# Zeros from GpSimd instead of transfers, the third table's magnitudes further back, and the row maximum a slot later

## The chip, the cores and the metric

The kernel runs on 8 cores of one Trainium2 chip, as one program. Each core takes 256 of 2048 samples; the cores don't exchange anything. The metric is the device time of the slowest core, in microseconds (us), the median of several executions.

## The reference

A recommendation model: a small network over dense inputs, 26 tables of which 20 rows per sample are summed, the products of all pairs of the 27 vectors, and a second network.

```python
x = _mlp(dense_x, bot, sigmoid_last=False)                  # 13 -> 512 -> 256 -> 64
pooled = jax.vmap(lambda tab, ix: jnp.take(tab, ix, axis=0).sum(axis=1))(tables, indices)   # 26 tables of 12500 x 64
Tcat = jnp.concatenate([x[:, None, :], jnp.transpose(pooled, (1, 0, 2))], axis=1)
Z = jnp.einsum('bim,bjm->bij', Tcat, Tcat)
R = jnp.concatenate([x, Z[:, li, lj]], axis=1)              # lower triangle of the 27 x 27 products
return _mlp(R, top, sigmoid_last=True)                      # 415 -> 512 -> 256 -> 1
```

## The kernel before

Four of the 26 tables are read by gathering rows with GpSimd's indirect transfers (`gather_bag`). The other 22 are "counted": how often a sample draws a row is counted by a product of one-hot matrices, and then the whole table is multiplied by the counts. This is the main loop: `for t in range(C)`, 22 periods, one for each table, of 9 slots (`UNITS`) each. Every engine has its own written order of the same loop, and semaphores tie them together. In period t the counts of table t+1 are made and the sums of table t are formed.

- **DVE** builds the one-hot matrices in pairs of units (`onehot_pair`, L904 and L912), splits each table into a high and a low f16 part (`make_hi` L945, `make_lo` L954, four pieces `PIECES` of 28, 28, 28 and 14 row groups), and handles the scale of the table: `max_rows` (L923) takes the maximum over the magnitudes of the four pieces in each partition, `max_all`, `take_exp` and `make_scale` finish it. It also adds a table's two parts into `newest` (L966).
- **PE** counts one unit (`count_unit`, L547, ten matmuls), spreads the row maxima over all partitions (`spread_max`, L574), sums eleven row groups of the table (`sum_rows`, L561) and, in ten of the periods, multiplies four columns of vectors with all others (`grams`, L603).
- **ACT** unpacks each unit's counts from PSUM to int32 (`unpack_unit`, L711), takes the magnitudes of the pieces of a table two periods ahead (`sum_abs`, L720), makes one of the high parts (L727), takes the low sums (`take_lo`, L736) and copies vectors into `slots` (`set_slots`, L761; `slot_dense`, L798).
- **SP** loads the tables piece by piece into `raw_first` (even tables) and `raw_last` (odd tables) (`load_chunk`, L415). A piece of table t is loaded when the low part of that piece of table t-2 is made (`lo_done`).

A unit of counts is held in one of two PSUM buffers, so PE may count unit n only after ACT has unpacked unit n-2. DVE builds one-hot matrices three slots ahead, in a ring of three pairs.

Where things stand in the loop is set by numbers. `abs_slot` says after which unpack a piece's magnitudes follow; in period 0, where tables 1 and 2 are both open, it is `first_abs_slot` (table, piece). `ROWMAX_SLOT` is the slot in which DVE makes `max_rows` for table t+2; `SPREAD_SLOT`, 9, is slot 0 of the next period, in which PE spreads it right after its count; `TOP_SLOT` is 10. Within a slot of DVE the order is: steps of the maximum, then the one-hot pair, then the high and low parts. `max_rows` waits for all magnitudes of its table (`bound_act`). For table 1 the steps are earlier (`early_slot`).

`slots` (one group of 32 columns per sample, 16 KB in each partition) and half of `newest` must be zero before vectors are written into them. Before, GpSimd writes zeros into one tile of 128 x 512, and SP copies it out by six transfers between the loads of table 3 (L437); `slot_dense`, in period 2, slot 5, waits for all of them.

Of the kernel before, what the change touches and what calls it, by code (L numbers as in the profile page):

```python
# [87 lines left out]
def build_program(T, ROWS, D, B, L, NBOT, NTOP):  # L88
# [66 lines left out]
    def sem(name):  # L155
        return ctx.enter_context(nc.semaphore(name))
# [4 lines left out]
    with ctx:  # L161
# [7 lines left out]
        zeros_made = sem("zeros_made")  # L169
# [50 lines left out]
        zeros = sb(ctx, "zeros", [P, BANK])  # L220
# [104 lines left out]
        first_abs_slot = {0: (1, 2), 1: (1, 3), 3: (2, 0), 4: (2, 1), 5: (2, 2), 6: (2, 3)}  # L325
        DENSE_PERIOD, DENSE_SLOT = 2, 5

        ROWMAX_SLOT, SPREAD_SLOT, TOP_SLOT, EXP_SLOT, SCALE_SLOT = 7, UNITS, UNITS + 1, UNITS + 1, UNITS + 2
# [78 lines left out]
        with nc.Block() as block:  # L407

            @block.sync
            def _(sp):  # L410
# [25 lines left out]
                def zero(dst):  # L436
                    sp.dma_start(dst, zeros[0:dst.shape[0], :].rearrange("p (a x) -> p a x", a=1).to_broadcast(  # L437
                        [dst.shape[0], dst.shape[1], BANK])).then_inc(slots_zeroed, 16)

                slot_blocks = slots[:, :, :].rearrange("p s k -> p (s k)").rearrange("p (a x) -> p a x", x=BANK)  # L440
                blocks = P * QUAD // BANK // NP
                sp.wait_ge(zeros_made, 1)
                for q in range(NP):
                    load_chunk(3, q)
                    zero(slot_blocks[:, q * blocks:(q + 1) * blocks, :])
                    if q < TILES:
                        zero(newest[q * D:(q + 1) * D, TILES - 1 - q, :, :, :].rearrange(
                            "p s k i -> p (s k i)").rearrange("p (a x) -> p a x", x=BANK))
# [35 lines left out]
            def _(pool):  # L484
# [42 lines left out]
                nc.gpsimd.memset(zeros[:, :], 0.0).then_inc(zeros_made, 1)  # L527
                pool.wait_ge(consts_ready, CONSTS)
                pool.sem_inc(pool_waited, 1)
# [177 lines left out]
            def _(act):  # L707
# [85 lines left out]
                def slot_dense():  # L793

                    act.wait_ge(slots_zeroed, 16 * (NP + TILES))
                    act.wait_ge(bot_act, len(bot_steps))
                    for h in range(TILES):
                        last = nc.scalar.copy(slots[h * D:(h + 1) * D, :, 0].rearrange("p (x k) -> p k x", k=4),  # L798
                                              feats[0:D, 0, h * P:(h + 1) * P].rearrange("p (k x) -> p k x", k=4))
                    last.then_inc(dense_kept, 1)  # L800
# [314 lines left out]
```

## Time and profile before

| | us |
|---|---|
| median of three runs | 474.56 (473.16 to 475.55) |
| the profiled execution | 473.54 |
| its slowest core (4), first to last instruction | 472.0 |
| its fastest core (6) | 466.4 |
| busy on core 4: DVE / ACT / PE | 424.6 / 420.3 / 419.3 |

In the rows below, times are us from the start of the core's span unless a column says otherwise, all of core 4. A row of a timeline is one or several instructions of a kind; in brackets stands how long the engine was idle just before and what ended that. "raw_last" and "raw_first" are the two buffers of tables. Slot 0 of the periods 1, 2 and 3 begins on PE just before its spreads at 53.16, 74.95 and 92.39 us.

### The profile page before, as it was taken

What the parts mean: (1) busy time and instruction counts of PE and PEld (TensorE: products, weight loads), DVE (VectorE), ACT (ScalarE), POOL (GpSimd) and SP (SyncE); (2) the same over time, 40 slices, a digit from 0 to 9 for tenths busy, and PEclk for the clock granted to TensorE, in tenths of its full rate; (3) what the DMA queues carried; (4) which work ended last, traced back from release to release, by engine and by line L of the source; (5) the groups of instructions that cost most, each with busy time, mean ns of one, the idle gap of its engine ahead of it and who ended that gap; (6) DMA issues with size and microseconds to landing.
All of it is one profiled execution on the core that took longest, in us unless ns stands there. A gap on an engine that the chain in (4) does not pass through costs nothing.

```text
span 472.0 us, 11966 instructions; the slowest of 8 cores (466.4 to 472.0 us)
## 1 busy us (share of the span) xinstructions
PE 419.3 (89%) x4604; PEld 323.2 (68%) x4604; DVE 424.6 (90%) x630; ACT 420.3 (89%) x495; POOL 314.8 (67%) x174
## 2 busy tenths in 40 slices
PE   1886969899989889998899979999888999899996
PEld 1554647578866667876778657786656877567895
DVE  6799898999999999999999999899999899999232
ACT  3896979999999999999999999999999999996134
POOL 3005777677888878568888888878868746785000
PEclk9987998999999999999999998999998999999999
DMA  7786797675676765667757667577676674817000
GB/s 196 258 277 205 202 330 219 157 211 165 203 214 178 209 171 156 209 160 218 211 171 208 182 162 222 139 212 194 153 210 168 190 210 109 213 13 215 2 1 1
DMA packets 41909, 84.06 MB, mean 178 GB/s; under 512 B 28142, under 2 KB 28271, under 8 KB 41724
## 3 DMA queue, kind: packets, MB, share of 16 engines
q1 hardware_dynamic: 22396, 78.03, 51.3%
q0 software_dynamic: 19456, 5.25, 11.4%
q8 instruction: 37, 0.61, 0.5%
q14 instruction: 20, 0.16, 0.1%
HBM read 80.06 MB, written 0.59 MB: 171 GB/s over the span
## 4 chain that ended last, share of the span: by engine, by line
PE 42%; ACT 31%; issue 16%; DMA 5%; DVE 4%; SPq 1%; ACTq 0%; DVEq 0%
PE ps L561 25%; ACT absolute L720 13%; ACT counts L711 10%; PE ps L547 7%; PE ps L603 6%; DMA raw_first<-counted 3%; ACT parts L727 3%; DMA raw_last<-counted 2%; ACT staging L771 2%; PE ps L623 2%; ACT slots L761 2%; DVE feats L398 1%; ACT lo_part L736 1%; PE ps L615 1%; DVE parts L954 1%
## 5 line engine op out<-in xcount | busy, mean ns | idle before, releaser
L500 POOL DMA_INDIRECT rows<-table,look x160 | 311.1, 1945 | 116.2 <-issue 71.8
L561 PE MATMUL ps<-counts,parts 128*128 128x256 fp8e3 x2156 | 285.2, 280 | 0.2 <-ACT counts L711 0.2
L711 ACT CAST counts<-ps 128x990 int32<-128x990 f32 (+1 forms) x198 | 219.9, 1138 | 12.8 <-PE ps L547 11.3
L561 PEld LDWEIGHTS ps<-counts,parts 128*128 128x128 f16 x2156 | 196.7, 97 | 50.6 <-ACT counts L711 0.4
L547 PE MATMUL ps<-onehot_c,onehot_p 60*128 60x99 bf16 x1892 | 81.3, 213 | 32.1 <-ACT counts L711 19.9
L547 PEld LDWEIGHTS ps<-onehot_c,onehot_p 60*128 60x128 bf16 x1892 | 50.9, 97 | 66.3 <-ACT counts L711 34.3
L954 DVE SCALAR_TENSOR_TENSOR parts<-raw_last,coef,parts 128x1792 f16<-128x1792 f32 (+1 forms) x44 | 81.1, 1846 | 1.1 <-ACT parts L727 0.7
L954 DVE SCALAR_TENSOR_TENSOR parts<-raw_first,coef,parts 128x1792 f16<-128x1792 f32 (+1 forms) x44 | 81.3, 1848 | 0.8 <-ACT parts L727 0.4
L904 DVE TENSOR_TENSOR onehot_p<-iota_by_lane,place 128x1280 bf16<-128x1280 bf16 (+1 forms) x110 | 81.3, 739 | 0.7
L720 ACT ACTIVATE absolute<-raw_first 128x1792 bf16<-128x1792 f32 (+1 forms) x43 | 64.9, 1509 | 7.3 <-DMA raw_first<-counted 7.1
L720 ACT ACTIVATE absolute<-raw_last 128x1792 bf16<-128x1792 f32 (+1 forms) x43 | 64.9, 1509 | 3.1 <-DMA raw_last<-counted 2.8
L912 DVE TENSOR_TENSOR onehot_c<-column_c,weighted_s 128x990 bf16<-128x990 bf16 (+1 forms) x110 | 66.8, 607 | 0.0
L603 PEld LDWEIGHTS ps<-newest,slots 128*128 128x128 f32 x320 | 42.1, 194 | 12.4 <-issue 11.1
L603 PE MATMUL ps<-newest,slots 128*128 128x32 f32 (+1 forms) x320 | 42.6, 259 | 8.7 <-ACT slots L761 7.4
L945 DVE TENSOR_SCALAR parts<-raw_last,coef 128x1792 f16<-128x1792 f32 (+1 forms) x33 | 32.9, 997 | 0.1
L945 DVE TENSOR_SCALAR parts<-raw_first,coef 128x1792 f16<-128x1792 f32 (+1 forms) x33 | 32.7, 992 | 0.2
L966 DVE SCALAR_TENSOR_TENSOR newest<-ps,coef,lo_part 64x128 f32<-64x128 f32 x44 | 19.6, 444 | 7.1 <-ACT lo_part L736 6.4
L891 DVE TENSOR_TENSOR column_c<-iota_by_lane,place 128x1452 bf16<-128x1452 bf16 x22 | 20.2, 919 | 2.1
L727 ACT ACTIVATE parts<-raw_first,coef 128x1792 f16<-128x1792 f32 x11 | 19.7, 1790 | 0.0
L727 ACT ACTIVATE parts<-raw_last,coef 128x1792 f16<-128x1792 f32 x11 | 19.7, 1788 | 0.0
L574 PE MATMUL ps<-ident,bound 128*128 128x128 f32 x44 | 11.0, 332 | 5.5 <-DVE bound L923 5.5
L398 DVE COPY feats<-ps 32x32 f32<-32x32 f32 x32 | 6.8, 214 | 9.9 <-PE ps L615 9.4
(61 smaller groups left out, 183.4 us busy)
## 6 DMA issues: line engine op xcount, KB each, us to landing
raw_first<-counted SPq DMA_DIRECT2D x33, 896.0 KB
raw_last<-counted SPq DMA_DIRECT2D x33, 896.0 KB
raw_first<-counted SPq DMA_DIRECT2D x11, 448.0 KB
raw_last<-counted SPq DMA_DIRECT2D x11, 448.0 KB
rows<-table,look POOLq DMA_INDIRECT x160
slots<-zeros SPq DMA_DIRECT2D x4, 512.0 KB
wt<-w_top SPq DMA_DIRECT2D x1, 1792.0 KB, 8.6
bottom_cols<-bottom_rest SPq DMA_DIRECT2D x1, 579.5 KB
```

What stands on the lines that cost most here:

```text
L500: nc.gpsimd.indirect_dma_start(rows[:, n % RING, l % SUMS, :], None, tables[n // TILES], bass.IndirectOffsetOnAxis(ap=look[:, n, l:l + 1]. ...
L547: last = nc.tensor.matmul(unit_ps[n % 2][:, h, x * HC:(x + 1) * HC], onehot_p[own, r, sub, :, lane], onehot_c[own, r, sub, :, :, lane].rea ...
L561: mm = nc.tensor.matmul(acc[t % 2][:, 0:B], parts[:, j, :], count_bytes[t % 2][:, j % COLS, 0:B, j // COLS], start=(j == 0), stop=(j == SP ...
L603: last = nc.tensor.matmul(banks[gram_bank][:, i * w:(i + 1) * w], slots[:, 4 * x:4 * x + 4, :].rearrange("p k s -> p (k s)"), newest[:, :, ...
L711: nc.scalar.copy(counts[t % 2][:, :, u * UG * GS:(u * UG + g) * GS].rearrange("p c (g h s) -> p h g c s", h=HALVES, s=HS), unit_ps[n % 2][ ...
L720: nc.scalar.activation(absolute[:, 0:PIECES[q], :], raws[t % 2][:, chunk(q), :], ACT.Abs, accum_out=bound[:, t, q:q + 1])._wait_ge(chunk_l ...
L727: hi = nc.scalar.activation(parts[:, chunk(q), 0:D], raws[t % 2][:, chunk(q), :], ACT.Copy, scale=coef[:, t, 0:1])
L891: tt(column_c[:, :, :, :], numbers, by_lane(1, COLS), ALU.is_equal).then_inc(weighted, 1)
L904: places = tt(onehot_p[:, n % RINGP, 0:s1 - s0, :, :], numbers, at, ALU.is_equal)
L912: tt(onehot_c[:, n % RINGP, 0:s1 - s0, :, :, :], cols, mask, ALU.mult).then_inc(onehots_ready, 1)
L945: hi = ts(parts[:, chunk(q), 0:D], raws[t % 2][:, chunk(q), :], coef[:, t, 0:1], None, ALU.mult)
L954: nc.vector.scalar_tensor_tensor(parts[:, chunk(q), D:2 * D], raws[t % 2][:, chunk(q), :], coef[:, t, 0:1], parts[:, chunk(q), 0:D], ALU.m ...
```

## The change

There are three edits. The zero tile and its six transfers go, and GpSimd clears `slots` and two halves of `newest` by memsets of its own, before its first gather. In period 0 the last three pieces of table 2 (the third table) have their magnitudes taken after units 6, 7 and 8 instead of 4, 5 and 6. `ROWMAX_SLOT` is 8 instead of 7.

```diff
-        first_abs_slot = {0: (1, 2), 1: (1, 3), 3: (2, 0), 4: (2, 1), 5: (2, 2), 6: (2, 3)}
+        first_abs_slot = {0: (1, 2), 1: (1, 3), 3: (2, 0), 6: (2, 1), 7: (2, 2), 8: (2, 3)}
...
-        ROWMAX_SLOT, SPREAD_SLOT, TOP_SLOT, EXP_SLOT, SCALE_SLOT = 7, UNITS, UNITS + 1, UNITS + 1, UNITS + 2
+        ROWMAX_SLOT, SPREAD_SLOT, TOP_SLOT, EXP_SLOT, SCALE_SLOT = 8, UNITS, UNITS + 1, UNITS + 1, UNITS + 2
...
-                sp.wait_ge(zeros_made, 1)
                 for q in range(NP):
                     load_chunk(3, q)
-                    zero(slot_blocks[:, q * blocks:(q + 1) * blocks, :])
-                    if q < TILES:
-                        zero(newest[q * D:(q + 1) * D, TILES - 1 - q, :, :, :].rearrange(
-                            "p s k i -> p (s k i)").rearrange("p (a x) -> p a x", x=BANK))
...
-                nc.gpsimd.memset(zeros[:, :], 0.0).then_inc(zeros_made, 1)
+
                 pool.wait_ge(consts_ready, CONSTS)
+                nc.gpsimd.memset(slots[:, :, :], 0.0).then_inc(slots_zeroed, 1)
+                for h in range(TILES):
+                    pool.wait_ge(slots_zeroed, 1 + h)
+                    nc.gpsimd.memset(newest[h * D:(h + 1) * D, TILES - 1 - h, :, :, :], 0.0).then_inc(slots_zeroed, 1)
+                pool.wait_ge(slots_zeroed, 1 + TILES)
                 pool.sem_inc(pool_waited, 1)
...
-                    act.wait_ge(slots_zeroed, 16 * (NP + TILES))
+                    act.wait_ge(slots_zeroed, 1 + TILES)
```

The order on ACT in period 0, from the first magnitude of table 2 (in `raw_first`) to the first unpack of period 1, before ("CAST counts" is the unpack of a unit, "128x2x3x33x3" the last and smaller unit, "ACTIVATE parts" the high part):

```order
L720 ACTIVATE absolute,bound<-raw_first 128x1792 [waits bound_act,chunk_loaded0_0]
L711 CAST counts1<-ps 128x2x5x33x3 [waits unit_counted]
L720 ACTIVATE absolute,bound<-raw_first 128x1792 [waits bound_act,chunk_loaded0_1]
L711 CAST counts1<-ps 128x2x5x33x3 [waits unit_counted]
L720 ACTIVATE absolute,bound<-raw_first 128x1792 [waits bound_act,chunk_loaded0_2]
L711 CAST counts1<-ps 128x2x5x33x3 [waits unit_counted]
L720 ACTIVATE absolute,bound<-raw_first 128x896 [waits bound_act,chunk_loaded0_3]
L711 CAST counts1<-ps 128x2x5x33x3 [waits unit_counted]
L711 CAST counts1<-ps 128x2x3x33x3 [waits unit_counted]
L727 ACTIVATE parts<-raw_last,coef 128x28x64 [waits scale_ready,chunk_summed]
L711 CAST counts0<-ps 128x2x5x33x3 [waits unit_counted]
```

and now (the lines of the changed file are 8 lower):

```order
L712 ACTIVATE absolute,bound<-raw_first 128x1792 [waits bound_act,chunk_loaded0_0]
L703 CAST counts1<-ps 128x2x5x33x3 [waits unit_counted] x3
L712 ACTIVATE absolute,bound<-raw_first 128x1792 [waits bound_act,chunk_loaded0_1]
L703 CAST counts1<-ps 128x2x5x33x3 [waits unit_counted]
L712 ACTIVATE absolute,bound<-raw_first 128x1792 [waits bound_act,chunk_loaded0_2]
L703 CAST counts1<-ps 128x2x3x33x3 [waits unit_counted]
L719 ACTIVATE parts<-raw_last,coef 128x28x64 [waits scale_ready,chunk_summed]
L712 ACTIVATE absolute,bound<-raw_first 128x896 [waits bound_act,chunk_loaded0_3]
L703 CAST counts0<-ps 128x2x5x33x3 [waits unit_counted]
```

Three unpacks now stand in a row, and the half-size magnitude of table 2 stands behind the last unpack and the high part.

On DVE, at the end of period 0 and of every later one (slots 6 to 8), before:

```order
L904 TENSOR_TENSOR onehot_p<-iota_by_lane,place 128x1280
L912 TENSOR_TENSOR onehot_c<-column_c,weighted_s 128x990
L923 TENSOR_REDUCE bound<-bound 128x1
L954 SCALAR_TENSOR_TENSOR parts<-raw_last,coef,parts 128x28x64
L904 TENSOR_TENSOR onehot_p<-iota_by_lane,place 128x1280
```

and now:

```order
L896 TENSOR_TENSOR onehot_p<-iota_by_lane,place 128x1280
L904 TENSOR_TENSOR onehot_c<-column_c,weighted_s 128x990
L946 SCALAR_TENSOR_TENSOR parts<-raw_last,coef,parts 128x28x64
L915 TENSOR_REDUCE bound<-bound 128x1
L896 TENSOR_TENSOR onehot_p<-iota_by_lane,place 128x1280
```

The row maximum ("bound<-bound") and the low part of the table's second piece have changed places.

## Rows read from the trace of the kernel before

**Rows 1.** The page: DVE's busy us (share of the span); the chain by engine.
```profile
PE 419.3 (89%) x4604; PEld 323.2 (68%) x4604; DVE 424.6 (90%) x630; ACT 420.3 (89%) x495; POOL 314.8 (67%) x174
...
PE 42%; ACT 31%; issue 16%; DMA 5%; DVE 4%; SPq 1%; ACTq 0%; DVEq 0%
```

**Rows 2.** The cores: span of each and its mean granted clock.
```profile
core 4: 472.0 us, clock 0.978
...
core 6: 466.4 us, clock 0.993
```

**Rows 3.** Timeline of ACT: start, us, line, what, how often, idle before.
```profile
44.00 1.17 ACT L711 CAST counts<-ps 128x990 int32<-128x990 f32 x1 [4.34 <-PE ps L547]
...
50.53 0.94 ACT L720 ACTIVATE absolute<-raw_first 128x896 bf16<-128x896 f32 x1
...
51.47 1.82 ACT L711 CAST counts<-ps 128x990 int32<-128x990 f32 x2
53.16 1.79 ACT L727 ACTIVATE parts<-raw_last,coef 128x1792 f16<-128x1792 f32 x1
...
61.13 1.70 ACT L720 ACTIVATE absolute<-raw_last 128x1792 bf16<-128x1792 f32 x1 [0.66 <-DMA raw_last<-counted]
...
67.17 1.70 ACT L720 ACTIVATE absolute<-raw_last 128x1792 bf16<-128x1792 f32 x1 [2.13 <-DMA raw_last<-counted]
```

**Rows 4.** Timeline of DVE, same columns, head and first periods.
```profile
13.75 2.02 DVE L915 TENSOR_REDUCE bound<-raw_first 128x1 f32<-128x1792 f32 x1 [1.96 <-DMA raw_first<-counted]
...
40.01 0.15 DVE L923 TENSOR_REDUCE bound<-bound 128x1 f32<-128x5 f32 x1
...
51.60 0.16 DVE L923 TENSOR_REDUCE bound<-bound 128x1 f32<-128x5 f32 x1 [2.27 <-ACT absolute L720]
...
53.66 0.82 DVE L904 TENSOR_TENSOR onehot_p<-iota_by_lane,place 128x1280 bf16<-128x1280 bf16 x1
...
72.00 0.16 DVE L923 TENSOR_REDUCE bound<-bound 128x1 f32<-128x5 f32 x1 [1.84 <-ACT absolute L720]
...
90.96 0.16 DVE L923 TENSOR_REDUCE bound<-bound 128x1 f32<-128x5 f32 x1 [0.38 <-ACT absolute L720]
```

**Rows 5.** The chain of waits, in order of time: start, us, what.
```profile
57.73 9.41 DMA raw_last<-counted
```

**Rows 6.** Engines from 45 to 66 us; last three: granted clock, DMA share, GB/s.
```profile
45.00:66.00 21.00, 18.77 (x224) 13.38 (x222) 18.60 (x26) 19.32 (x22) 15.60 (x8) 0.98 0.80 217
```

**Rows 7.** Timeline of GpSimd: two memsets of the head.
```profile
4.09 0.22 POOL L521 MEMSET ident<- 128x128 f32 x1
...
4.89 0.52 POOL L527 MEMSET zeros<- 128x512 f32 x1
```

**Rows 8.** Timeline of PE: counts (L547) and spreads (L574) of periods 0 and 1.
```profile
40.31 0.77 PE L574 MATMUL ps<-ident,bound 128*128 128x128 f32 x2 [4.48 <-DVE bound L923]
...
46.18 0.41 PE L547 MATMUL ps<-onehot_c,onehot_p 60*128 60x99 bf16 x10
...
51.31 0.32 PE L547 MATMUL ps<-onehot_c,onehot_p 60*128 60x99 bf16 x6
...
53.16 0.49 PE L574 MATMUL ps<-ident,bound 128*128 128x128 f32 x2
```

**Rows 9.** Timeline of PE: spreads, and the first products of vectors (L603).
```profile
112.30 0.49 PE L574 MATMUL ps<-ident,bound 128*128 128x128 f32 x2
...
166.57 0.49 PE L574 MATMUL ps<-ident,bound 128*128 128x128 f32 x2
...
169.49 0.60 PE L603 MATMUL ps<-newest,slots 128*128 128x32 f32 x4 [1.18 <-ACT slots L761]
```

**Rows 10.** Timeline of DVE: the one-hot pair with which slot 8 began.
```profile
112.02 0.82 DVE L904 TENSOR_TENSOR onehot_p<-iota_by_lane,place 128x1280 bf16<-128x1280 bf16 x1
...
168.06 0.81 DVE L904 TENSOR_TENSOR onehot_p<-iota_by_lane,place 128x1280 bf16<-128x1280 bf16 x1
```

**Rows 11.** The waits, whole span: who waited for whom, us, times, longest.
```profile
DVE bound L923 <- ACT absolute L720: 7.3, 7, 2.3
```

More of the change, by code:

```diff
@@ L168, in build_program @@
         consts_ready = sem("consts_ready")
-        zeros_made = sem("zeros_made")
         slots_zeroed = sem("slots_zeroed")
@@ L218, in build_program @@
         bt2 = top_cols[0:1, TOP_COLS - 1:TOP_COLS]
-        zeros = sb(ctx, "zeros", [P, BANK])
         slots = sb(ctx, "slots", [P, P, QUAD])
@@ L434, in _ @@
                     load_chunk(2, q)
[L436 to L441, printed above, removed]
-                sp.wait_ge(zeros_made, 1)
                 for q in range(NP):
                     load_chunk(3, q)
-                    zero(slot_blocks[:, q * blocks:(q + 1) * blocks, :])
-                    if q < TILES:
-                        zero(newest[q * D:(q + 1) * D, TILES - 1 - q, :, :, :].rearrange(
-                            "p s k i -> p (s k i)").rearrange("p (a x) -> p a x", x=BANK))
                 def keep_products(stage):
```

## The prediction

> **What bounds the kernel now.** I read the page first, then the per-core view, then the chain of waits, and then the timelines of ACT, DVE and PE side by side in the first four periods. There is no single bound: DVE is busy 90% of the span, ACT and PE 89%, and the chain runs by time through PE (42%) and ACT (31%), and DVE has 4% of it [rows 1]. A period is one table, nine slots. From the row maximum at 72.00 us to that at 90.96 us it lasts 18.96 us, in which DVE has a gap of only 0.38 us [rows 4]; the three engines run close together, and a delay of one is soon a delay of all. The slowest core is core 4 (472.0 us), the fastest core 6 (466.4 us) [rows 2]. The profiled execution took 473.54 us; the median of the three runs is 1.02 us above it.
>
> What is not steady is the head. In period 1 ACT waits twice for pieces of table 3, 0.66 and 2.13 us [rows 3]; DVE waits for ACT at the row maximum (L923) 2.27 us in period 0, 1.84 us in period 1 and 0.38 us in period 2 [rows 4]. These waits are what the change is near.
>
> **Part 1, the zeros.** Six transfers go from the SP queue, 4 x 512 KB and 2 x 256 KB, 2.5 MB. They stand between the loads of table 3. The load of its third piece leaves at 57.73 us, lies on the chain for 9.41 us [rows 5] and ends ACT's wait at 67.17 us [rows 3]. At the 217 GB/s that the core moved there [rows 6], a piece of 896 KB alone takes about 4.2 us. Without the zeros that piece lands about 5 us earlier and both ACT waits (2.79 us in sum) go.
>
> What is added is three GpSimd memsets. A memset of 128 elements took 0.22 us and one of 512 took 0.52 us [rows 7], so 0.3 us for 384 elements, 0.78 ns each. 4096 elements: 0.22 + 3968 x 0.78 ns = 3.3 us; the two of 1024 elements, 0.92 us each; sum 5.2 us. The other end is proportional to the whole row of 512: 8 x 0.52 + 2 x 1.04 = 6.2 us. They begin at about 4.9 us and end by 10 to 11 us. GpSimd's next work are the gathers, which need row numbers that are loaded behind table 1, and ACT wants the zeroed tile only in period 2. I cost them at nothing. If they slowed DVE while they run, DVE has 1.96 us to give before it starts the piece at 13.75 us [rows 4].
>
> The Trainium skill, page "SBUF — State Buffer", section "Who interferes with whom", says that GpSimd and a VectorE instruction in a two-port mode lock each other out for a whole instruction, while a VectorE instruction with two inputs contends only with a GpSimd instruction that reads. By that rule the one-hot builds of the head are safe from a memset and only a scalar-operand instruction caught behind the long one would wait, at most its 3.3 us; no row before shows a memset of that length.
>
> **Part 2, the third table's magnitudes.** This is where I expect the loss. In before, ACT fills the gaps in which PE counts units of table 1 with magnitudes of table 2: unit 4 at 44.00, a magnitude, unit 5, a magnitude, unit 6, then the last (half-size) magnitude at 50.53, the last two units at 51.47 and the high part at 53.16 us [rows 3]. No magnitude there waits for a DMA. Now three units stand in a row after unit 4. PE delivers them at its own pace: the count of unit 5 starts at 46.18 us and takes 0.41, that of unit 8 starts at 51.31 us, so 1.71 us per unit [rows 8], because eleven sums stand between them. Start to start (a row less its overlap of 0.1 us with the next) a unit costs ACT 1.05 us, a magnitude 1.7, both last units 1.69 together, so the last 0.64, and the high part 1.68 us [rows 3]. So ACT: unit 4 until 45.05; idle until 46.6; unit 5 until 47.7; idle until 48.3; unit 6 until 49.4; magnitude until 51.1; unit 7 until 52.1; magnitude until 53.8; unit 8 until 54.5; high part until 56.15; and only then the last magnitude, until 57.1. ACT idles 2.2 us that it did not idle, and the last magnitude, which the row maximum of table 2 needs, starts 5.6 us later (56.15 against 50.53).
>
> DVE is at that point at 51.60 - 2.27 = 49.33 us [rows 4]. It now makes the low part first, until 51.3, and then waits for the magnitude: L923 came 1.07 us after its start (51.60 against 50.53), so it comes at 57.2 us. The one-hot pair behind it starts at 57.3 instead of 53.66: **DVE is 3.6 us late**. Queued behind this wait are that pair, the rest of table 1's parts and the loads that they release; PE waits for it too, since the spread of the maximum at 53.16 us becomes 57.4, after which PE runs at a lower clock for a while, as it did after the 4.48 us wait at 40.31 us (two matmuls of the spread 0.77 instead of 0.49 us [rows 8]).
>
> **Period 1.** From 53.66 to 72.00 - 1.84 = 70.16 us DVE had 16.5 us of work and no wait [rows 4]. So now 57.3 + 16.5 = 73.8, low part until 75.8, row maximum at once (ACT, whose DMA waits are gone, ends table 3's magnitudes near 73 us), next pair at 75.9 against 72.00 + 0.07 + 2.0 = 74.07: 1.8 us late. In period 2 the 0.38 us wait [rows 4] goes as well: **1.45 us late**, with hardly a gap to catch up in for a long while. ACT stands about where it stood: some 3 us late after PE's stall and low clock, less 2.79 us of DMA waits.
>
> **Part 3, the row maximum a slot later**, in every period. It takes L923 past a low part of 2.0 us. That is worth something only where DVE waited there. But PE now gets the maximum 0.15 us after slot 8 begins and starts 0.15 us after that (40.01 + 0.15, then 40.31 [rows 4, 8]), so spreading cannot start earlier than DVE's slot 8 + 0.30 us. I compare this in the stretches in which PE is on the chain. At the end of period 3 slot 8 began at 112.02 and PE spread at 112.30 [rows 9, 10]: with DVE 1.45 us late PE is at 113.77, 1.47 us late. At the end of period 6 slot 8 began at 168.06 and PE had spread at 166.57, ahead of it; to the end of its sums it was 1.74 us more, and PE waited 1.18 us for ACT's slots until 169.49 [rows 9, 10]. Now: 168.06 + 1.45 + 0.30 = 169.81, plus 1.74 = 171.55, against 169.49: **2.06 us late**. Of these 0.6 us are the reorder's own price, the rest is carried from the head. At the other places where PE is ahead like this its waits for ACT are as long as the lead or longer. From 170 us on PE and ACT hand the chain to each other without slack, so 2.06 us stay to the end. That DVE's waits at L923 in the second half go brings nothing: DVE is not on the chain there.
>
> **Sum.** DMA waits gone, but under a later DVE: 0. Head +1.45, later maximum +0.6: +2.05. Against the profiled execution 475.6 us; against the median, 474.56 + 2.05 = 476.6 us, +0.43%. A core without the DMA wait (core 6) keeps the whole 3.6 us and comes to 466.4 + 3.6 + 0.6 = 470.6, still below core 4 at 474.05.
>
> **Rivals.** *The relief wins.* If the lag of DVE doesn't reach PE and ACT, what remains is the lost wait for DMA. For it: the chain of before goes through the 9.41 us transfer [rows 5], and DVE has hardly a share of it. Against it: ACT's idle time between 45 and 48 us follows from PE's pace alone. It decides if the last magnitude of table 2 ends before 53.7 us. Gain between 1.84 us (DVE's wait in period 1) and 4.11 us (with the 2.27 us of period 0, which the low part put ahead of the row maximum would fill); in the middle 3.0: 474.56 - 3.0 = 471.6 us. *The two cancel.* At L923 DVE waits 7.3 us for magnitudes in all [rows 11], of which the three of [rows 4] are 4.5; the rest shows slack later on. If PE and ACT hold their old times until then, the lag is swallowed: 474.6 us. Against it is the margin of nothing at 112 us. *More than the lag.* PE's new waits could lower its clock in more places, as the one before 40.31 did [rows 8]. A slot of 1.71 us at half the clock is up to 1.7 us longer, and in a stretch that PE bounds nothing covers it. Two more falls, or the whole 3.6 us on a core that also has them: 479.5 us. *The change does not do what it says*: the loads are late for another reason and the DMA waits stay; then ACT too is behind in period 1, by 2.8 us, 477.5 us; it stands in the range. The memsets as a brake on DVE would have to cost more than 1.96 us to be seen; small.
>
> **Chances.** Forecast 0.52, relief wins 0.22, cancel 0.11, more than the lag or waits that stay 0.15. A measurement of this kernel tells a change of about 0.5% (2.4 us) from none. The forecast stands close below this bound, and its spread (+1 to +4, since the slowest core may be another) lies half beyond it: slower by over 0.5% 0.26 + 0.14 = 0.40; within 0.5% 0.26 + 0.11 + 0.05 (of the relief) + 0.01 = 0.43; faster 0.17. The range reaches to the middle of the relief and to the 479.5: 471.5 to 479.5. The likeliest case alone holds 475.5 to 478.5.
>
> **What would show it.** In ACT's timeline: three units with gaps before two of them at 45 to 49 us, and the half-size magnitude of table 2 starting at 56 us. DVE's row maximum near 57.2 us after a wait of about 5.9 us, and none in period 1. PE's spread of that maximum at 57.4 us. No wait for raw_last by ACT in period 1. From then on DVE 1.5 us late on core 4, 3.6 us on core 6. In period 6 PE spreading right behind DVE's slot 8. It would be wrong if that magnitude starts before 52 us, or if PE at 112 us stands where it stood.

## The result, and the profile after

| | before | after |
|---|---|---|
| median, 20 runs of each | 473.73 us (471.26 to 494.87) | 475.2 us (474.23 to 481.48) |
| ratio | | 1.0049 (95% interval 1.0031 to 1.0068) |
| slowest core of the profiled execution | core 4, 472.0 us | core 5, 472.8 us |
| median core of the dies | 468.0 / 467.6 us | 470.3 / 470.2 us |
| core 6, the fastest of both | 466.4 us | 468.6 us |

The kernel became slower by 0.5% (the ratio leaves out two disturbed executions, 494.87 us before and 481.48 us after; the two medians alone differ by 1.47 us, 0.3%). The slowest core of the profiled execution has lost little, the middle of the cores 2.5 us. The per-core view of after, for the rows that stood before in [rows 2]:

```profile
core 4: 470.4 us, clock 0.982
core 5: 472.8 us, clock 0.978
core 6: 468.6 us, clock 0.985
```

Core 4 alone came out 1.6 us shorter, with a higher granted clock than before (0.982 against 0.978); one execution of one core is a poor measure of 2 us. From here on single rows show the mechanism, and sizes are means over all cores.

The page of after (core 5), against [rows 1]:

```profile
PE 421.2 (89%) x4604; PEld 325.4 (69%) x4604; DVE 425.8 (90%) x630; ACT 421.6 (89%) x495; POOL 329.8 (70%) x176
...
PE 36%; DVE 26%; issue 18%; ACT 16%; DMA 2%; SPq 0%; DVEq 0%; ACTq 0%
```

The three engines do the same work (GpSimd's 15 us more are the memsets, 5.5 us, and gathers, 321 us on this core against 311 on core 4 before). The chain shows what moved: DVE's share went from 4% to 26%, ACT's from 31% to 16%, DMA's from 5% to 2%.

The timeline of ACT on core 4, from unit 4 of period 0 on (columns as in [rows 3]; `ACTIVATE absolute` is a magnitude, `ACTIVATE parts` the high part):

```profile
44.00 1.20 ACT L703 CAST counts<-ps 128x990 int32<-128x990 f32 x1 [4.54 <-PE ps L539]
45.88 1.20 ACT L703 CAST counts<-ps 128x990 int32<-128x990 f32 x1 [0.67 <-PE ps L539]
47.58 1.19 ACT L703 CAST counts<-ps 128x990 int32<-128x990 f32 x1 [0.51 <-PE ps L539]
48.64 1.70 ACT L712 ACTIVATE absolute<-raw_first 128x1792 bf16<-128x1792 f32 x1
...
53.67 1.79 ACT L719 ACTIVATE parts<-raw_last,coef 128x1792 f16<-128x1792 f32 x1
55.36 0.95 ACT L712 ACTIVATE absolute<-raw_first 128x896 bf16<-128x896 f32 x1
...
63.82 1.70 ACT L712 ACTIVATE absolute<-raw_last 128x1792 bf16<-128x1792 f32 x1
...
67.61 1.70 ACT L712 ACTIVATE absolute<-raw_last 128x1792 bf16<-128x1792 f32 x1
```

ACT now idles before units 5 and 6, for nothing but PE's pace, and the half-size magnitude starts at 55.36 us; in [rows 3] it stood at 50.53. The two magnitudes of table 3 at the end wait for no transfer any more.

The timeline of DVE on the same core, row maxima (L915) and what stands beside them:

```profile
49.25 2.08 DVE L946 SCALAR_TENSOR_TENSOR parts<-raw_last,coef,parts 128x1792 f16<-128x1792 f32 x1
56.43 0.16 DVE L915 TENSOR_REDUCE bound<-bound 128x1 f32<-128x5 f32 x1 [5.10 <-ACT absolute L712]
56.50 0.82 DVE L896 TENSOR_TENSOR onehot_p<-iota_by_lane,place 128x1280 bf16<-128x1280 bf16 x1
...
74.91 0.15 DVE L915 TENSOR_REDUCE bound<-bound 128x1 f32<-128x5 f32 x1
74.98 0.82 DVE L896 TENSOR_TENSOR onehot_p<-iota_by_lane,place 128x1280 bf16<-128x1280 bf16 x1
...
168.46 0.15 DVE L915 TENSOR_REDUCE bound<-bound 128x1 f32<-128x5 f32 x1
168.53 0.81 DVE L896 TENSOR_TENSOR onehot_p<-iota_by_lane,place 128x1280 bf16<-128x1280 bf16 x1
```

One wait of 5.10 us stands where [rows 4] have 2.27, and it is the only one that the row maximum still has for a magnitude (the second line below; in [rows 11] there were seven, 7.3 us). In its place PE's spread now waits for the row maximum 12 times, 19.7 us (the first line below), where before, on core 4, it waited 2 times and 5.5 us:

```profile
PE ps L566 <- DVE bound L915: 19.7, 12, 5.1
...
DVE bound L915 <- ACT absolute L712: 5.1, 1, 5.1
```

The timeline of PE, spreads (L566), sums (L553) and the products of vectors (L595) of after, core 4:

```profile
43.89 1.60 PE L553 MATMUL ps<-counts,parts 128*128 128x256 fp8e3 x11
45.42 0.41 PE L539 MATMUL ps<-onehot_c,onehot_p 60*128 60x99 bf16 x10
...
56.73 0.77 PE L566 MATMUL ps<-ident,bound 128*128 128x128 f32 x2 [4.25 <-DVE bound L915]
57.29 2.55 PE L553 MATMUL ps<-counts,parts 128*128 128x256 fp8e3 x11
...
168.86 0.46 PE L566 MATMUL ps<-ident,bound 128*128 128x128 f32 x2 [1.75 <-DVE bound L915]
169.16 1.42 PE L553 MATMUL ps<-counts,parts 128*128 128x256 fp8e3 x11
170.47 0.60 PE L595 MATMUL ps<-newest,slots 128*128 128x32 f32 x4
```

After its 4.25 us wait PE runs low for a while: the granted clock is 0.50 from 57 to 60 us (1.2 GHz, half of the full 2.4), and eleven sums take 2.55 us, against 1.42 later. At 168.86 the spread comes 0.33 us behind the start of DVE's slot 8 at 168.53, where in [rows 9] it ran ahead of it.

### The profile page after: what moved, and what is told of

The parts are those of the page before. It is cut to its first block, busy times and chain, and to the rows that moved or that the text cites. A ratio compares the mean times of both kernels' runs of the same rounds, so it can differ in the third digit from the quotient of the medians.

```text
span 472.8 us, 11964 instructions; the slowest of 8 cores (468.6 to 472.8 us)
## 1 busy us (share of the span) xinstructions
PE 421.2 (89%) x4604; PEld 325.4 (69%) x4604; DVE 425.8 (90%) x630; ACT 421.6 (89%) x495; POOL 329.8 (70%) x176
## 4 chain that ended last, share of the span: by engine, by line
PE 36%; DVE 26%; issue 18%; ACT 16%; DMA 2%; SPq 0%; DVEq 0%; ACTq 0%
PE ps L553 21%; DVE parts L946 8%; ACT absolute L712 6%; PE ps L539 5%; PE ps L595 5%; DVE onehot_c L904 5%; ACT counts L703 5%; DVE onehot_p L896 4%; DVE parts L937 3%; ACT parts L719 3%; DMA raw_first<-counted 2%; PE ps L615 2%; DVE newest L958 2%; DVE feats L396 1%; ACT staging L763 1%
## 5 line engine op out<-in xcount | busy, mean ns | idle before, releaser
L487 POOL DMA_INDIRECT rows<-table,look x160 | 321.1, 2007 | 101.5 <-issue 67.5
L553 PE MATMUL ps<-counts,parts 128*128 128x256 fp8e3 x2156 | 285.3, 280 | 0.0
L703 ACT CAST counts<-ps 128x990 int32<-128x990 f32 (+1 forms) x198 | 220.7, 1141 | 14.7 <-PE ps L539 13.7
L553 PEld LDWEIGHTS ps<-counts,parts 128*128 128x128 f16 x2156 | 196.8, 97 | 50.0
L595 PEld LDWEIGHTS ps<-newest,slots 128*128 128x128 f32 x320 | 43.0, 197 | 7.5 <-issue 6.0
L595 PE MATMUL ps<-newest,slots 128*128 128x32 f32 (+1 forms) x320 | 43.2, 261 | 4.1 <-ACT slots L753 2.9
L566 PE MATMUL ps<-ident,bound 128*128 128x128 f32 x44 | 11.0, 334 | 17.8 <-DVE bound L915 17.8
L566 PEld LDWEIGHTS ps<-ident,bound 128*128 128x128 f32 x44 | 6.9, 198 | 20.7 <-issue 19.9
L719 ACT ACTIVATE parts<-raw_last,coef 128x1792 f16<-128x1792 f32 x11 | 19.7, 1790 | 0.0
```

The source lines that it names most:

```text
L487: nc.gpsimd.indirect_dma_start(rows[:, n % RING, l % SUMS, :], None, tables[n // TILES], bass.IndirectOffsetOnAxis(ap=look[:, n, l:l + 1]. ...
L553: mm = nc.tensor.matmul(acc[t % 2][:, 0:B], parts[:, j, :], count_bytes[t % 2][:, j % COLS, 0:B, j // COLS], start=(j == 0), stop=(j == SP ...
L595: last = nc.tensor.matmul(banks[gram_bank][:, i * w:(i + 1) * w], slots[:, 4 * x:4 * x + 4, :].rearrange("p k s -> p (k s)"), newest[:, :, ...
L703: nc.scalar.copy(counts[t % 2][:, :, u * UG * GS:(u * UG + g) * GS].rearrange("p c (g h s) -> p h g c s", h=HALVES, s=HS), unit_ps[n % 2][ ...
L719: hi = nc.scalar.activation(parts[:, chunk(q), 0:D], raws[t % 2][:, chunk(q), :], ACT.Copy, scale=coef[:, t, 0:1])
```

## The experiments

All kernels below compute the whole output. Two theories stand against each other: the prediction's (the late magnitude makes DVE late, zeros and row maximum matter little), and the rival that the row maximum, in all 22 periods, carries the loss. The last three runs ask whether the same order can be pushed the other way, and what the row maximum costs in the steady periods. The runs below were made on three chips; each ratio is to runs of before on the same chip. "Lag" in this table is how much later than in before DVE comes through the row maximum of a table, counted from that of table 1, mean over eight cores of the profiled execution; where the row maximum stands in slot 8, the 2.00 us of the low part ahead of it are taken off. "Mean core" is the mean span of all cores in all executions that the ratio uses, 469.0 us for before, and has no interval; "clock" is the mean granted clock in them, as a share of 2.4 GHz.

| kernel | ratio to before (95%) | lag at table 2 / 4 / last | mean core, us | clock |
|---|---|---|---|---|
| before | 1 | 0 | 469.0 | 0.986 |
| whole change | 1.0049 (1.0031 to 1.0068) | +2.75 / +1.66 / +2.50 | 471.7 | 0.980 |
| zeros alone | 0.9978 (0.9953 to 1.0003) | +0.07 / -0.96 / -0.68 | 468.5 | 0.987 |
| magnitudes alone | 1.0086 (1.0062 to 1.0110) | +5.22 / +4.92 / +4.56 | 473.5 | 0.981 |
| row maximum alone | 0.9989 (0.9971 to 1.0007) | -1.87 / -0.76 / +0.45 | 469.3 | 0.985 |
| zeros, row maximum | 0.9963 (0.9944 to 0.9982) | -1.86 / -1.52 / +0.55 | 468.5 | 0.986 |
| zeros, magnitudes | 1.0063 (1.0038 to 1.0088) | +5.29 / +4.35 / +4.02 | 472.7 | 0.982 |
| magnitudes, row maximum | 1.0038 (1.0011 to 1.0064) | +3.10 / +1.98 / +2.95 | 471.5 | 0.981 |
| whole, magnitudes one unit back | 1.0001 (0.9972 to 1.0031) | +0.51 / -0.21 / +0.53 | 469.2 | 0.986 |
| zeros, row maximum late in period 0 only | 0.9953 (0.9928 to 0.9977) | -1.89 / -1.50 / -0.85 | 467.4 | 0.987 |
| the same, again | 0.9940 (0.9915 to 0.9965) | -1.89 / -1.55 / -0.94 | 467.1 | 0.988 |
| zeros, magnitudes earlier | 0.9915 (0.9882 to 0.9948) | -2.18 / -2.62 / -2.29 | 466.0 | 0.988 |

### Each edit alone

**Zeros alone**: the whole change with both order edits taken back.

```diff
-        first_abs_slot = {0: (1, 2), 1: (1, 3), 3: (2, 0), 6: (2, 1), 7: (2, 2), 8: (2, 3)}
+        first_abs_slot = {0: (1, 2), 1: (1, 3), 3: (2, 0), 4: (2, 1), 5: (2, 2), 6: (2, 3)}
...
-        ROWMAX_SLOT, SPREAD_SLOT, TOP_SLOT, EXP_SLOT, SCALE_SLOT = 8, UNITS, UNITS + 1, UNITS + 1, UNITS + 2
+        ROWMAX_SLOT, SPREAD_SLOT, TOP_SLOT, EXP_SLOT, SCALE_SLOT = 7, UNITS, UNITS + 1, UNITS + 1, UNITS + 2
```

> Only the zeros: GpSimd's memsets in place of the six transfers; magnitudes and row maximum where they were before. Theory (the loss is the order of the magnitudes, carried by DVE; the zeros cost nothing on GpSimd and cost before 1.8 to 2.8 us of waits): ACT's waits for raw_last in period 1 (0.66 and 2.13 us) and DVE's 1.84 us wait at L923 there are gone, DVE's 2.27 us wait in period 0 stays; 1.8 to 2.8 us faster than before, ratio 0.994 to 0.996. Rival (the transfers were hidden, since DVE and PE have their own pace): within 0.5 us of before, ratio 0.999 to 1.001. Rival (memsets slow DVE in the head): slower, with DVE's one-hot rows between 5 and 11 us longer than 0.82 and 0.67 us.

Measured: 472.51 us against 473.63, ratio 0.9978, whose interval just reaches 1. DVE's timeline, core 4:

```profile
52.28 0.16 DVE L915 TENSOR_REDUCE bound<-bound 128x1 f32<-128x5 f32 x1 [2.07 <-ACT absolute L712]
...
70.77 0.15 DVE L915 TENSOR_REDUCE bound<-bound 128x1 f32<-128x5 f32 x1
```

The wait of period 0 stays (2.07 us), that of period 1 (1.84 us in [rows 4]) is gone on every core: it came from the transfers, which had held up table 3. The gain is smaller than expected (1.8 to 2.8 us), about 1 us. Core 4 was a poor guide to its size: in before five of the eight cores had this wait, 0.88 to 2.10 us, and three had none. The mean over the eight is 0.96 us, and 0.96 us is the lead that DVE has at table 4.

**Magnitudes alone**: before, with the new `first_abs_slot`.

```diff
-        first_abs_slot = {0: (1, 2), 1: (1, 3), 3: (2, 0), 4: (2, 1), 5: (2, 2), 6: (2, 3)}
+        first_abs_slot = {0: (1, 2), 1: (1, 3), 3: (2, 0), 6: (2, 1), 7: (2, 2), 8: (2, 3)}
```

> Only the third table's magnitudes moved behind units 6, 7 and 8; zeros by DMA and the row maximum in slot 7 as before. Theory: the half-size magnitude of table 2 starts about 11 us after the unpack of unit 4 and DVE's L923 waits for it in slot 7, ahead of a low part, so DVE's next pair begins 57.2 + 2.1 = 59.3 instead of 53.7 us, 5.6 us late, and the load of table 3's second piece leaves as much later; 3.5 to 5.6 us slower than before, ratio 1.008 to 1.012, so slower than the whole change. Rival (the magnitudes' order is harmless, the loss comes from the later maximum in every period): within 0.5 us of before.

Measured: 477.77 us, ratio 1.0086, the worst of all. DVE, core 0:

```profile
56.78 0.16 DVE L923 TENSOR_REDUCE bound<-bound 128x1 f32<-128x5 f32 x1 [6.74 <-ACT absolute L720]
56.85 2.08 DVE L954 SCALAR_TENSOR_TENSOR parts<-raw_last,coef,parts 128x1792 f16<-128x1792 f32 x1
```

With the row maximum in slot 7 the wait is 6.74 us and the low part comes after it instead of filling it. The loss sits in this edit.

**Row maximum alone**: before, with `ROWMAX_SLOT` 8.

```diff
-        ROWMAX_SLOT, SPREAD_SLOT, TOP_SLOT, EXP_SLOT, SCALE_SLOT = 7, UNITS, UNITS + 1, UNITS + 1, UNITS + 2
+        ROWMAX_SLOT, SPREAD_SLOT, TOP_SLOT, EXP_SLOT, SCALE_SLOT = 8, UNITS, UNITS + 1, UNITS + 1, UNITS + 2
```

> Only the row maximum a slot later; zeros by DMA and magnitudes as before. Theory: in period 0 DVE makes the low part in the time in which it waited 2.27 us, so its next pair begins at about 51.7 instead of 53.7 us, and PE's spread behind slot 8 costs 0.6 us later; 0.5 to 1.5 us faster than before, ratio 0.997 to 0.999. Rival (PE's waits for the maximum in every period are the loss): 2 us slower than before, ratio 1.004, with PE waiting at L574 in ten or more periods.

Measured: 473.67 us, ratio 0.9989: no difference. PE's spread waits 8 to 11 times on the cores for 10.6 to 13.7 us in all, and the time stands where it stood. The rival is out, which asked for 1.004 (the interval ends at 1.0007): that many new waits of PE are not the loss. What they cost in the steady periods, if anything, a gain in period 0 makes up (lag -1.87 at table 2, +0.45 at the end); the last two runs below take that apart.

### Pairs

**Zeros and row maximum**, that is the whole change with the magnitudes as before.

```diff
-        first_abs_slot = {0: (1, 2), 1: (1, 3), 3: (2, 0), 6: (2, 1), 7: (2, 2), 8: (2, 3)}
+        first_abs_slot = {0: (1, 2), 1: (1, 3), 3: (2, 0), 4: (2, 1), 5: (2, 2), 6: (2, 3)}
```

> The whole change without the new order of the magnitudes: memsets and the later row maximum. Theory: both waits of DVE in the head (2.27 and 1.84 us) are filled, DVE is up to 4 us ahead at the end of period 1, of which 0.6 us go to PE's later spreads: 2 to 3.4 us faster than before, ratio 0.993 to 0.996, and 4 to 5.5 us faster than the whole change. Rival (the later maximum is the loss): as slow as the whole change, ratio 1.003 to 1.006.

Measured: 472.23 us, ratio 0.9963, at the weak end of what was expected: without the magnitude edit the change is a gain. DVE, core 0:

```profile
50.06 2.08 DVE L946 SCALAR_TENSOR_TENSOR parts<-raw_last,coef,parts 128x1792 f16<-128x1792 f32 x1
52.33 0.16 DVE L915 TENSOR_REDUCE bound<-bound 128x1 f32<-128x5 f32 x1 [0.18 <-ACT absolute L712]
...
55.70 2.08 DVE L946 SCALAR_TENSOR_TENSOR parts<-raw_last,coef,parts 128x1792 f16<-128x1792 f32 x1 [1.27 <-ACT parts L719]
```

The low part fills what with the zeros alone was a wait of 2.07 us (core 4), but DVE, now early, meets ACT's high part too soon and waits 1.27 us there.

**Zeros and magnitudes**, the whole change with the row maximum in slot 7.

```diff
-        ROWMAX_SLOT, SPREAD_SLOT, TOP_SLOT, EXP_SLOT, SCALE_SLOT = 8, UNITS, UNITS + 1, UNITS + 1, UNITS + 2
+        ROWMAX_SLOT, SPREAD_SLOT, TOP_SLOT, EXP_SLOT, SCALE_SLOT = 7, UNITS, UNITS + 1, UNITS + 1, UNITS + 2
```

> The whole change without the later row maximum: memsets and the new order of the magnitudes. Theory (the order of the magnitudes is the loss): DVE now waits at the row maximum ahead of the low part and not behind it, so its next pair begins 2.0 us later than in the whole change, of which 0.6 us come back since PE spreads earlier in every later period; ratio to before 1.006 to 1.008. Rival (the later row maximum is the loss): within 0.5 us of before, ratio 0.999 to 1.001.

Measured: 476.73 us, ratio 1.0063. Slot 8 of period 0 on core 5 of this kernel:

```profile
54.97 0.16 DVE L915 TENSOR_REDUCE bound<-bound 128x1 f32<-128x5 f32 x1 [6.74 <-ACT absolute L712]
...
57.04 0.82 DVE L896 TENSOR_TENSOR onehot_p<-iota_by_lane,place 128x1280 bf16<-128x1280 bf16 x1
```

In the chain of the whole change this one-hot starts at 55.28 us on that core. So beside the late magnitudes the later row maximum gives back 1.8 us on this core, and 2.5 us in the mean of the eight (lags +5.29 against +2.75).

**Magnitudes and row maximum**, the zeros as before: before with both lines of numbers changed.

```diff
-        first_abs_slot = {0: (1, 2), 1: (1, 3), 3: (2, 0), 4: (2, 1), 5: (2, 2), 6: (2, 3)}
+        first_abs_slot = {0: (1, 2), 1: (1, 3), 3: (2, 0), 6: (2, 1), 7: (2, 2), 8: (2, 3)}
...
-        ROWMAX_SLOT, SPREAD_SLOT, TOP_SLOT, EXP_SLOT, SCALE_SLOT = 7, UNITS, UNITS + 1, UNITS + 1, UNITS + 2
+        ROWMAX_SLOT, SPREAD_SLOT, TOP_SLOT, EXP_SLOT, SCALE_SLOT = 8, UNITS, UNITS + 1, UNITS + 1, UNITS + 2
```

> The whole change without the memsets: the zeros by DMA, the magnitudes in the new order, the row maximum a slot later. Theory: as the whole change, and ACT's waits for raw_last come back in period 1, behind a DVE that is late anyway; the zeros alone were worth 0.2%, so ratio to before 1.005 to 1.009. Rival (without a free DMA queue the new order costs much more, since it needs the loads of table 3 early): over 1.010.

Measured: 475.1 us, ratio 1.0038, below what was expected. The interval overlaps that of the whole change (1.0031 to 1.0068), and the mean core is 471.5 against 471.7 us: here the zeros' transfers cost nothing that the time shows, as the sum had it, and 0.3 to 0.45 us in the lags. ACT's waits for raw_last, which were expected back, did not come on any core.

That is not because DVE is late. With the magnitudes alone DVE is later still, and there ACT waits for raw_last on all eight cores, 1.9 to 4.7 us; taking the transfers away beside it (zeros and magnitudes) is worth about 0.5 us, in the lags from table 4 on and in the mean core against before on the same chip. What differs is when the load of table 3's second piece leaves, which waits for the low part of table 1's second piece. SP's timeline of core 4, in this kernel, in before and with the magnitudes alone:

```profile
50.83 0.34 SPq L415 DMA_DIRECT2D raw_last<-counted  x1
...
53.82 0.34 SPq L415 DMA_DIRECT2D raw_last<-counted  x1
...
60.23 0.34 SPq L415 DMA_DIRECT2D raw_last<-counted  x1
```

With the row maximum in slot 8 the low part stands ahead of DVE's long wait, so the load leaves 3 us sooner than before, while ACT, behind the late magnitude, needs it later. With the row maximum alone the load also leaves early (51.12 us), but ACT isn't late, and it still waits for raw_last on seven of eight cores.

### The order of the magnitudes, pushed both ways

**One unit back**: the whole change, with the last three pieces behind units 5, 6 and 7.

```diff
-        first_abs_slot = {0: (1, 2), 1: (1, 3), 3: (2, 0), 6: (2, 1), 7: (2, 2), 8: (2, 3)}
+        first_abs_slot = {0: (1, 2), 1: (1, 3), 3: (2, 0), 5: (2, 1), 6: (2, 2), 7: (2, 3)}
```

> The whole change, but the three magnitudes of table 2 behind units 5, 6 and 7 instead of 6, 7 and 8, one slot earlier; the half-size one then stands ahead of the last unit and the high part. Theory (what counts is when the last magnitude ends, against DVE's arrival at the row maximum near 51 us): it ends 2 to 3 us earlier than in the whole change, DVE waits 2 to 3 us instead of 4.8, and the time comes down by as much: ratio to before 0.998 to 1.001. Rival (it is the units in a row that PE needs or not): as the whole change, 1.004 to 1.006.

Measured: 473.47 us, ratio 1.0001. DVE, core 7:

```profile
54.85 0.16 DVE L915 TENSOR_REDUCE bound<-bound 128x1 f32<-128x5 f32 x1 [2.93 <-ACT absolute L712]
```

The wait is 1.86 to 3.00 us on the eight cores. Halfway in the order, halfway in the time: the ratios are 0.9963, 1.0001 and 1.0049 for magnitudes as before, one unit further back and two.

**Earlier**: zeros by memset, row maximum in slot 7, and all four pieces of table 2 one unit earlier than in before.

```diff
-        first_abs_slot = {0: (1, 2), 1: (1, 3), 3: (2, 0), 6: (2, 1), 7: (2, 2), 8: (2, 3)}
+        first_abs_slot = {0: (1, 2), 1: (1, 3), 2: (2, 0), 3: (2, 1), 4: (2, 2), 5: (2, 3)}
...
-        ROWMAX_SLOT, SPREAD_SLOT, TOP_SLOT, EXP_SLOT, SCALE_SLOT = 8, UNITS, UNITS + 1, UNITS + 1, UNITS + 2
+        ROWMAX_SLOT, SPREAD_SLOT, TOP_SLOT, EXP_SLOT, SCALE_SLOT = 7, UNITS, UNITS + 1, UNITS + 1, UNITS + 2
```

> Edit two turned round: memsets, row maximum in slot 7 as before, and the four magnitudes of table 2 behind units 2, 3, 4 and 5, one slot earlier than before, so that the second falls into the 4.3 us in which ACT waits for PE. Theory: the half-size magnitude ends at about 50 us, near DVE's arrival at L923 (49.3), so DVE's 2.3 us wait of period 0 shrinks to under 1 us and no later period pays; ratio to before 0.993 to 0.996, as good as the late row maximum for the third table alone. Rival (the third piece is not loaded so early, or the unpacks behind the magnitudes hold PE up): 0.997 to 1.000, with ACT waiting for raw_first near 44 us.

Measured: 469.56 us (468.81 to 471.26) against 473.46, ratio 0.9915. It beats both kernels, and the kernel below, run on the same chip (0.9940). It is a little better than expected (0.993 to 0.996), a range that the interval still reaches. ACT, core 3:

```profile
38.54 1.71 ACT L712 ACTIVATE absolute<-raw_first 128x1792 bf16<-128x1792 f32 x1
...
41.25 1.72 ACT L712 ACTIVATE absolute<-raw_first 128x1792 bf16<-128x1792 f32 x1
...
44.18 1.19 ACT L703 CAST counts<-ps 128x990 int32<-128x990 f32 x1 [1.12 <-PE ps L539]
...
47.97 0.95 ACT L712 ACTIVATE absolute<-raw_first 128x896 bf16<-128x896 f32 x1
```

and DVE on that core:

```profile
49.77 0.15 DVE L915 TENSOR_REDUCE bound<-bound 128x1 f32<-128x5 f32 x1
...
51.83 0.82 DVE L896 TENSOR_TENSOR onehot_p<-iota_by_lane,place 128x1280 bf16<-128x1280 bf16 x1
```

In [rows 3] ACT idled 4.34 us ahead of the unit at 44.00, while PE waited for table 1's row maximum; on core 3 of before it was 2.92 us. A magnitude stands in that gap now and 1.12 us is left of it. The last magnitude starts at 47.97 us, the row maximum waits for nothing on any core, and the lead of 2.2 us is still there in the last period (-2.29).

### The row maximum's price in the steady periods

**Late in period 0 only**: zeros by memset, magnitudes as before, slot 8 in period 0 and slot 7 in all others.

```diff
-        first_abs_slot = {0: (1, 2), 1: (1, 3), 3: (2, 0), 6: (2, 1), 7: (2, 2), 8: (2, 3)}
+        first_abs_slot = {0: (1, 2), 1: (1, 3), 3: (2, 0), 4: (2, 1), 5: (2, 2), 6: (2, 3)}
...
-            table = t + 2 if u == step else t + 1 if t > 0 and u + UNITS == step else C
+            slot = ROWMAX_SLOT - 1 if step == ROWMAX_SLOT and t > 0 else step
+            table = t + 2 if u == slot else t + 1 if t > 0 and u + UNITS == slot else C
```

> Memsets, magnitudes as before, and the row maximum a slot later for the third table alone (period 0); all later periods make it in slot 7. Theory (the later maximum helps in the head and costs in the steady periods by PE's wait for the spread): PE waits at the spread only in the head, and the kernel is 0.5 to 1.5 us faster than with the later maximum everywhere; ratio to before 0.993 to 0.996. Rival (PE's waits there are covered): the same as with it everywhere, 0.996 to 0.997.

> The same kernel as with the row maximum late for the third table alone, again, on the same chip as the run with the earlier magnitudes: ratio to before 0.993 to 0.997 if its 0.9953 was no accident of one chip.

Measured: 471.56 us (ratio 0.9953), and on another chip 471.01 us (0.9940). The spread's waits on core 4 are back to two:

```profile
PE ps L567 <- DVE bound L916: 5.1, 2, 3.6
```

and on core 4 of the pair with slot 8 throughout (zeros and row maximum) they are ten, beside waits of DVE itself for PE and for ACT:

```profile
PE ps L566 <- DVE bound L915: 12.7, 10, 4.5
...
DVE parts L937 <- PE ps L553: 5.2, 7, 1.1
DVE parts L946 <- ACT parts L719: 5.1, 9, 1.3
```

Core 4 is the worst of that kernel. In the mean of the eight cores DVE waits 5.9 us in all at its high and low parts there, 2.3 us in the kernel that is late once, and 0.8 us in before.

The intervals of the two ratios overlap, but the lags point the same way as the waits: both kernels lead by 1.5 us at table 4; in the last period the one that is late in every period is 0.55 behind, the other still 0.85 to 0.94 ahead. The sizes are rough, since the profiled execution of the first kernel was its slowest (475.14 us), and a period before the last its lag is only 0.1. Over all executions, each kernel against before on its own chip, the mean cores are 0.85 and 1.24 us apart. So the later row maximum earns its 1.9 us once, in period 0, and in every period costs about 1 us in all.

## Why the prediction held, and where it didn't

**The sum.** Forecast +0.43%, measured +0.49% (0.31 to 0.68). In microseconds the median is 1.4 below the forecast, of which 0.83 is the median of before, which was 474.56 over three runs and 473.73 over twenty; the measured 475.2 lies just below the 475.5 to 478.5 that the likeliest case alone was given. The mean core lost 2.7 us, forecast 2.05. That the percentages come so close is luck in part: DVE is less late in period 0 than forecast and wins less back in period 1, as the next paragraphs show, and the two misses cancel.

**Zeros at nothing.** Held for this change. The waits for table 3 went, and the kernel with the same orders and with the transfers is no slower than the whole change. The reason given, that the relief lies under a later DVE, is only half of it: it also takes the low part ahead of the row maximum, which sends the load off early. With the row maximum in slot 7 the zeros still cost something beside a later DVE. The memsets, in GpSimd's timeline:

```profile
5.01 3.51 POOL L516 MEMSET slots<- 128x4096 f32 x1
8.64 2.01 POOL L519 MEMSET newest<- 64x1024 f32 x2
```

5.5 us in all, between the two ends of 5.2 and 6.2. The one-hot builds that DVE makes while they run:

```profile
5.90 0.82 DVE L896 TENSOR_TENSOR onehot_p<-iota_by_lane,place 128x1280 bf16<-128x1280 bf16 x1
6.64 0.67 DVE L904 TENSOR_TENSOR onehot_c<-column_c,weighted_s 128x990 bf16<-128x990 bf16 x1
```

They take 0.82 and 0.67 us, as anywhere else. This agrees with the Trainium skill, page "SBUF — State Buffer", section "Who interferes with whom", by which a two-input VectorE instruction is held up only by a GpSimd instruction that reads.

**The late magnitude.** The mechanism held row for row (two gaps, high part, then the last magnitude; waits for PE's pace alone), and its undoing, its halving and its reversal moved the time the way it says. The size was off on core 4: 55.36 us instead of 56.15, DVE's wait 5.10 instead of 5.9, its slot 8 at 56.50, so 2.8 us late instead of 3.6. The term that failed is the time of unit 5, taken as 46.18 us from [rows 8]. It is not fixed: between units 4 and 5 stand eleven sums that PE did in 2.36 us in before's execution and 1.60 in after's (43.89 us), where its clock had come back sooner. Before's own trace had the warning: from the spread to the count of unit 5 it is 4.83 to 5.87 us on its eight cores, and core 4, which the forecast reads, is the longest. From unit 5 on the pace of 1.71 us held (45.42, 47.13, 48.84 us). Over the eight cores DVE is 2.75 us late.

**Periods 1 and 2.** From slot 8 to slot 8 the forecast gave 18.5 us of work without a wait; measured, 56.50 to 74.98, 18.48. The lag there is 0.9 us on core 4 (forecast 1.8, less the 0.8 above) and by 168 us 0.47. PE's spread at 112 us, whose move was named as a sign, came 0.54 us later on core 4 (112.84), forecast 1.47. Over the cores the lag is +1.66 at table 4, forecast 1.45: of the 2.75 us DVE won back 1.1 and not 2.15, because the waits of 1.84 and 0.38 us, read on core 4, are 0.96 us in the mean of the cores in period 1. Core 6 did not keep its 3.6 us and come out 4.2 longer, as forecast: its DVE was still 3.9 us late at 224 us, 2.6 a period later, where before had waited 1.23 us for a magnitude and the changed kernel did not, and it came out 2.2 us longer. Nor was it a core without a DMA wait: in before its ACT waited 0.95 us for raw_last at 63.99 us, though DVE didn't.

**The row maximum.** Spread no sooner than slot 8 + 0.30: measured 0.33 at 168 us. From there to the products of vectors it is 1.61, so 1.94 from slot 8, where before had 169.49 - 168.06 = 1.43: the reorder's own price for PE is 0.51 at this place, forecast 0.6. It did not reach DVE on this core, whose lag is 0.4 us at 168 and at 206 us. The step that failed is the sentence that at the other places PE's waits for ACT cover the price. The spread waits 11 to 14 times on the cores, 17.0 to 19.7 us (before 2 times, 3.2 to 6.2); DVE in turn waits 3.7 us for PE and ACT at its high and low parts, mean of the cores, where before it was 0.8. The lag of the whole change grows from 1.66 at table 4 to 2.50 in the last period, 0.84 instead of 0.6. Without the late magnitudes the same costs about 1 us more than in the kernel that is late once.

**The clock.** The low spell behind the late row maximum was forecast; falls in more places stood as a rival at 0.15, not in the sum. The four kernels with the magnitudes two units back have a mean clock of 0.980 to 0.982 over all cores and executions, all others 0.985 to 0.988. The profiled executions show where: in these four every core has a group of eleven sums of 1.9 to 2.6 us between 55 and 62 us, and no core of any other kernel has one there. On core 4 of the whole change this spell cost DVE nothing, which waits for nothing from 56.50 to 74.91 us. The other place did cost. Near 168 us PE's wait for the row maximum, 1.75 us on every core, is followed by slow sums on five of the eight cores of the whole change, on none in before. On these five DVE's lag grows by 0.8 to 0.9 us between tables 8 and 10, on the other three by 0.1 at most; with the row maximum alone six cores grow by 0.7 to 0.9 and two by 0.1 at most, with the same split. That is 0.54 us in the mean of the cores, the larger part of the 0.84 above (after table 10 the lag goes up and down between 1.5 and 2.8). So at this place the later row maximum reaches DVE where the clock falls behind PE's new wait, and not on the cores where it stays up.

**The relief rival** (0.22, 471.6 us) is what happens without the magnitude edit: 472.23 us with zeros and row maximum. That it turns on whether the last magnitude ends before 53.7 us was the right point as far as the runs go: with that magnitude at its old place the change gains, at 55.36 us it loses.

What I never asked is whether the magnitudes could go earlier. [rows 3] hold the 4.34 us gap that gave the best kernel here. That kernel with a row maximum late in period 0 only was not tried; its row maximum there no longer waits on any core, so I would expect little of it.

## What to carry to other kernels

Where one engine serves two others, look for its gaps by what ends them: work that a third engine needs all of (a maximum over four pieces) belongs into the gap in which everything waits, and its last piece alone sets the time. Follow the last input, not the mean wait: putting work behind "units that are ready" turned a wait of 2 us into one of 5. Read every core, not the slowest alone: core 4 had both the longest delay of unit 5 and one of the longer waits for table 3, and the forecast was built on both. And undo a combined change one edit at a time: two edits here gain 0.4% together, and the third hid it.

## What the runs showed of the hardware

The granted clock doesn't follow from the length of a pause alone. On core 4 PE waited 4.48 us until 40.31 us before and 5.05 us after, and it was after the shorter wait that the second group of sums ran low (2.36 against 1.60 us). And near 168 us all eight cores of the changed kernel waited 1.75 us for the row maximum, and on five of them slow sums followed. Core 4 went on at 1.42 us for eleven sums, with a granted clock of 1.00 (2.4 GHz) from 169.2 to 170.6 us, core 5 so:

```profile
168.29 0.46 PE L566 MATMUL ps<-ident,bound 128*128 128x128 f32 x2 [1.75 <-DVE bound L915]
168.59 2.36 PE L553 MATMUL ps<-counts,parts 128*128 128x256 fp8e3 x11
170.74 0.90 PE L595 MATMUL ps<-newest,slots 128*128 128x32 f32 x4
```

The granted clock there is 0.54 from 168.6 to 171.0 us, near its lower level (1.2 GHz), and the same sums went at 0.6 of the rate. A memset of GpSimd over 64 partitions is no cheaper per element of a row than one over 128: 1.0 us for 1024 elements (two in 2.01), 3.51 us for 4096.
